# A sorted mixture of experts: the second half's indirect writes in four runs, the closing phase's gathers four at a time

## The chip, the cores and the metric

The kernel runs on one core of one Trainium2 chip. The metric is the device time of one execution in microseconds; the time before is the median of three runs.

## What is computed

The input x holds 8 batches of 256 tokens with 128 features, in float32. Four layers follow each other, each added to x after a layer norm: an attention with rotary positions, a transformer block, an attention whose scores come from a covariance, and the same transformer block again. The two blocks end in the mixture of experts that this change touches. Cut to that part:

```python
def moe_ff(x, w_gate, w1, b1, w2, b2):            # 2048 tokens of 128, 8 experts, top 2
    t = x.reshape(B * T, D)
    probs = softmax(t @ w_gate)
    tw, ti = top_k(probs, 2)
    tw = tw / sum(tw)
    for e in range(8):
        we = sum(where(ti == e, tw, 0))
        h = gelu(t @ w1[e] + b1[e]) @ w2[e] + b2[e]   # 128 -> 512 -> 128
        out = out + we[:, None] * h

def ffn(x, ...):
    h = x + attention(layer_norm(x, ln1), ...)
    return h + moe_ff(layer_norm(h, ln2), ...)

x = x + attn_a(layernorm(x)); x = x + ffn(layernorm(x))
x = x + attn_b(layernorm(x)); x = x + ffn(layernorm(x))
```

## The kernel before

The program is written engine by engine; each engine runs its instructions in the order in which they are written and waits on semaphores for the others. The four layers form two phases (`ph` 0 and 1): an attention layer, a transformer block's attention, and then that block's mixture. Within a phase the batches go through the attention stages in a software pipeline of steps.

The mixture computes only the experts that were chosen. The 2048 tokens are split into two halves of four batches. In a half there are 1024 tokens with two choices each, so 16 groups of 128 rows (`GROUPS` = 16). VectorE ranks them (`sort_rows`) so that rows of one expert stand together, each expert padded to whole tiles of 128 rows, and there are `NTL` = 23 tiles in a half, 46 in a phase (`NAT`). The steps of one half are these:

- POOL writes the normed tokens into a buffer in memory in sorted order: `scatter`, sixteen indirect DMAs of 128 rows, line 1560. They need the places from `sort_rows`.
- SP loads the sorted rows back, four tiles at a time (`load_x`, line 384). The first of these loads in a half waits for all sixteen writes. SP also loads each tile's expert weights (`load_w`, line 395), in one queue with the loads of rows.
- TensorE turns the rows (line 695), multiplies them by the first weights (line 707), ScalarE applies the GELU (line 951), TensorE multiplies by the second weights (line 720).
- VectorE copies each tile's result out of PSUM (`evacuate`, line 1312, once for each tile in order), which counts up the semaphore `evacuated`. ScalarE issues the store of each tile to a second buffer in memory (`store`, line 962).
- POOL gathers the results back into token order, again 128 rows for each indirect DMA (`gather`, line 1578), four for each batch, and VectorE adds them into x with their weights (`combine`, line 1323).

The two halves run one after the other on TensorE, tiles 0 to 22 and 23 to 45. The last batches of the second half finish their attention late, so its gate and its sort are done in between the first half's tiles: the sort behind tile 10. Directly behind it POOL, which has nothing else to do then, issues the second half's sixteen writes without waits between them.

The gathers of a half may start when all stores of that half have landed. In phase 0 they are spread over the next layer's steps. In phase 1 nothing follows, and the first half's gathers run beside the second half's tiles: gather x of batch b waits until tile NTL + 2 + 4b + x has been copied (`evacuated`), so one gather follows each tile from tile 25 on. The combines of these four batches stand on VectorE behind tiles 32, 36, 40 and 44. The second half's sixteen gathers close the kernel. All gathers share eight buffers (`NYG`), so each also waits until the one eight before it has been combined.

`need(engine, event, ph, i)` makes an engine wait until the i-th item of that phase, counted from 0, is done.

Of the kernel before, what the change touches and what calls it, by code (L numbers as in the profile page):

```python
# [15 lines left out]
TT = T // P  # L16
# [24 lines left out]
NTL = (GROUPS * P + E * (P - 1)) // P  # L41
# [2 lines left out]
LAG = 4  # L44
NXG, NW, NGB, NY, NYG = 2, 7, 5, 6, 8
XG = 4
GROUP = [(half * NTL + i, min(XG, NTL - i)) for half in range(2) for i in range(0, NTL, XG)]
NGRP = len(GROUP)
GROUP_OF = {first: q for q, (first, _) in enumerate(GROUP)}

# [27 lines left out]
def need(eng, event, layer, b, k=None):  # L78
    v = event.after(layer, b, k)
    if v > 0:  # L80
        eng.wait_ge(event.sem, v)
# [35 lines left out]
def build(nc, d, out):  # L117
    ctx = ExitStack()
    with ctx:
        def sb(name, shape, dt=F32):  # L120
            return ctx.enter_context(nc.sbuf_tensor(name, shape, dt))
# [7 lines left out]
        def sem(name):  # L129
            return ctx.enter_context(nc.semaphore(name))  # L130
# [57 lines left out]
        UT = sb("UT", [P, T])  # L188
        XT = sb("XT", [P, NXG, XG, D])
        XTT = sb("XTT", [P, 2, XG, P])  # L190
        Yb = sb("Yb", [P, NY, D])
# [107 lines left out]
        evacuated = BlockEvent(sem("evacuated"), 1, NAT)  # L299
# [31 lines left out]
        def group_at(at):  # L331

            return GROUP_OF.get(at + XG + 2) if at % NTL + XG + 2 < NTL else None

        def group_of(at):

            q = max(q for q, (first, _) in enumerate(GROUP) if first <= at)
            return q, at - GROUP[q][0]

# [9 lines left out]
        def _(sp):  # L349
# [27 lines left out]
            def load_x(ph, q):  # L377

                half, i = divmod(GROUP[q][0], NTL)
                n, k = GROUP[q][1], (ph * NGRP + q) % NXG  # L380
                if i == 0:
                    sp.wait_ge(scattered[half], 16 * GROUPS * (ph + 1))
                need(sp, x_turned, ph, q - NXG)
                sp.dma_start(XT[:, k, 0:n, :],
                             sorted_u[half][i * P:(i + n) * P, :].rearrange("(j p) d -> p j d", p=P)).then_inc(x_in[k], 16)
# [11 lines left out]
            for ph in range(2):  # L397
# [10 lines left out]
                for at in range(NAT):  # L408
                    if at + NW < NAT:
                        load_w(ph, at + NW)  # L410
                    if group_at(at - 1) is not None and group_at(at - 1) % (NGRP // 2) < NGRP // 2 - NXG:
                        load_x(ph, group_at(at - 1) + NXG)
                    if at == NTL - XG - 1:
                        for q in range(NGRP // 2, NGRP // 2 + 2 * NXG):
# [976 lines left out]
        def _(pool):  # L1391
# [158 lines left out]
            def scatter(ph, half):  # L1550

                need(pool, sorted_, ph, half, 10)
                need(pool, u_ready, 2 * ph + 1, HB * half + HB - 1, 6)
                if ph:
                    need(pool, x_turned, ph - 1, (half + 1) * NGRP // 2 - 1)
                else:
                    pool.wait_ge(zeroed, 2 * 16)
                for n in range(GROUPS):
                    b, t = divmod(half * HB * TT + n // 2, TT)
                    g.indirect_dma_start(sorted_u[half][:, :],  # L1560
                                         bass.IndirectOffsetOnAxis(ap=SLOT[:, half, n:n + 1], axis=0),
                                         U[:, b, t, :], None).then_inc(scattered[half], 16)

            def gather(ph, b, parts=range(2 * TT)):

                half = b // HB
                if b % HB == 0 and 0 in parts:
                    stored = ph * NAT + NTL * half + NTL
                    for k in range(NY):
                        pool.wait_ge(y_out[k], 16 * len(range(k, stored, NY)))  # L1570
                for x in parts:
                    n = (ph * NB + b) * 2 * TT + x
                    if ph and half == 0:
                        need(pool, evacuated, ph, NTL + 2 + b * 2 * TT + x)
                    if n >= NYG:
                        pool.wait_ge(mixed.sem, n - NYG + 1)
                    at = (b % HB) * 2 * TT + x
                    g.indirect_dma_start(Yg[:, n % NYG], None, sorted_y[half][:, :],  # L1578
                                         bass.IndirectOffsetOnAxis(ap=SLOT[:, half, at:at + 1], axis=0)).then_inc(
                        y_in[n % NYG], 16)  # L1580
# [26 lines left out]
            def step(u, t, a, m, n, p):  # L1607
                early = (t and LAYERS[t[0]] == "rope") or (n and LAYERS[n[0]] == "rope") or (3, 0) in (n, p)
                if early and p:
                    norm(*p)  # L1610
                fetched = p and p[0] == 2 and 0 < p[1] < NB - 1
                if u:
                    close(*u)
                if fetched:
                    gather(0, p[1] + 1, range(0, 1))
                if n:
                    if n == (3, 0):
                        clear_cov()
                    stack_k(*n)
                if fetched:  # L1620
                    gather(0, p[1] + 1, range(1, 2))
                if t:
                    unrope(*t)
                if n:
                    stack_q(*n)
                    stack_v(*n)
                if fetched:
                    gather(0, p[1] + 1, range(2, 3))
                if p and not early:
                    norm(*p)  # L1630
                if fetched:
                    gather(0, p[1] + 1, range(3, 4))

            for ph in range(2):
                for s in range(STEPS):
                    if ph == 0 and s == 2:
                        g.tensor_scalar(w_o["rope"][:], w_o["rope"][:], -1.0, None, ALU.mult).then_inc(ready_pool, 1)
                        prepare_ffn()
                    if ph == 0 and s == 5:
                        split_ffn()  # L1640
                    if ph == 0 and s == 7:
                        split_cov()
                    if ph and s == 0:
                        gather(0, 0)
                    step(*sequences(ph, s))
                    if ph and s == 0:
                        gather(0, 1)
                    if s == STEPS - DRAIN - 1:
                        scatter(ph, 0)
                    if s == STEPS - 1:  # L1650
                        scatter(ph, 1)
# [66 lines left out]
```

## Time and profile before

| | |
|---|---|
| median of 3 runs | 859.79 us (858.49 to 860.79) |
| the profiled execution | 862.72 us |
| its span on the core | 860.9 us |
| TensorE busy (matmuls) | 761.5 us, 88% |
| VectorE busy | 544.6 us, 63% |
| ScalarE busy | 542.7 us, 63% |
| GpSimd (POOL) busy | 484.1 us, 56% |
| indirect writes (line 1560) | 64 x 972 ns, 62.2 us |
| gathers (line 1578) | 64 x 972 ns, 62.2 us |

All engines run at once, so the shares don't add up, and an engine's idle time costs something only where another waits for it. What ends the time is read from the chain: from the last instruction back to what released it, again and again. Its shares of the span are given by engine and by line. A timeline gives each instruction's start and duration, and in brackets how long its engine was idle before it and what ended that.

### The profile page before, as it was taken

The page shows a single profiled execution, that of the slowest core. Times are in us where ns is not written, and L with a number is a line of the kernel's source. Part 1 is how long each engine was busy: PE and PEld are TensorE (multiplying, and loading weights), DVE is VectorE, ACT ScalarE, POOL GpSimd, SP SyncE. Part 2 cuts the span into 40 slices and gives each one's busy share as a digit, 9 for nine tenths or more (in the row PEclk, how much of TensorE's full clock was granted, in tenths as well). Part 3 has the DMA queues.
Part 4 walks back from the last instruction along what each step waited for, and adds up shares of the span by engine and source line. Part 5 has one row for each costly group of instructions (what it writes and reads, how often), then busy time and mean ns, then how long its engine had stood idle before and what let it go on. Part 6 is the DMA issues. An engine that isn't in the chain of part 4 may idle for free.

```text
span 860.9 us, 21301 instructions
## 1 busy us (share of the span) xinstructions
PE 761.5 (88%) x7166; PEld 545.7 (63%) x7166; DVE 544.6 (63%) x1370; ACT 542.7 (63%) x1264; POOL 484.1 (56%) x906
## 2 busy tenths in 40 slices
PE   1999999999999949987989999999999998998960
PEld 1755665666655539977975565666656545997960
DVE  5689998878898702212487887887888863131232
ACT  0377876887877727644546676778777862764630
POOL 6658678757773560615645664836677447042436
PEclk9999998999999969988999898999999975998995
DMA  9400000000000335665210000000000023565732
GB/s 273 127 3 2 3 2 3 3 3 3 3 3 2 98 101 163 178 183 165 81 40 14 17 16 8 3 3 3 3 3 3 3 65 122 145 189 158 239 111 70
DMA packets 57657, 56.29 MB, mean 65 GB/s; under 512 B 6856, under 2 KB 42448, under 8 KB 57552
## 3 DMA queue, kind: packets, MB, share of 16 engines
q1 hardware_dynamic: 39200, 39.13, 15.8%
q0 software_dynamic: 4096, 8.40, 3.1%
q10 hardware_dynamic: 14256, 7.41, 3.0%
q8 instruction: 61, 1.00, 0.5%
q14 instruction: 44, 0.36, 0.1%
HBM read 40.10 MB, written 14.29 MB: 63 GB/s over the span
## 4 chain that ended last, share of the span: by engine, by line
PE 48%; DVE 21%; POOL 15%; issue 8%; DMA 5%; ACT 2%; ACTq 0%; POOLq 0%; DVEq 0%
DVE M L1109 11%; PE bankO L466 10%; PE bankE L485 8%; POOL sorted_u L1560 7%; PE bankE L707 6%; PE bankE L439 6%; PE bankR L720 5%; POOL Yg L1578 3%; DVE QKV L1071 3%; PE bankR L452 2%; PE bankE L476 2%; PE bankR L506 2%; PE bankE L695 2%; DMA Yg<-sorted_y,SLOT 2%; PE bankR L536 1%
## 5 line engine op out<-in xcount | busy, mean ns | idle before, releaser
L1109 DVE TENSOR_REDUCE M<-bankR 128x2 f32<-128x512 f32 x512 | 326.5, 684 | 61.5 <-PE bankR L452 59.8
L834 ACT ACTIVATE Pr<-bankE 128x512 f32<-128x512 f32 x512 | 277.3, 595 | 112.6 <-PE bankE L439 110.3
L452 PE MATMUL bankR<-KQ 32*128 32x256 f32 x1024 | 171.2, 339 | 5.1 <-DVE M L1109 3.1
L466 PE MATMUL bankO<-Pr,Vx 128*32 128x256 f32 x2048 | 170.8, 407 | 0.5 <-ACT OT L828 0.3
L439 PEld LDWEIGHTS bankE<-KQ 32*128 32x128 f32 x1024 | 79.9, 190 | 97.2 <-issue 63.9
L439 PE MATMUL bankE<-KQ 32*128 32x256 f32 x1024 | 133.5, 338 | 0.0
L1312 DVE COPY Yb<-bankR 128x128 f32<-128x128 f32 x92 | 26.4, 290 | 159.8 <-PE bankR L720 157.7
L452 PEld LDWEIGHTS bankR<-KQ 32*128 32x128 f32 x1024 | 110.0, 191 | 17.1 <-DVE M L1109 12.7
L951 ACT ACTIVATE G<-bankE,W 128x128 f32<-128x128 f32 x368 | 100.8, 385 | 20.0 <-PE bankE L707 20.0
L1560 POOL DMA_INDIRECT sorted_u<-U,SLOT x64 | 62.2, 972 | 85.5 <-DVE past L1292 67.2
L707 PE MATMUL bankE<-XTT,W 128*128 128x128 f32 x736 | 105.1, 292 | 2.4 <-ACT G L951 1.8
L1578 POOL DMA_INDIRECT Yg<-sorted_y,SLOT x64 | 62.2, 972 | 75.4 <-DMA sorted_y<-Yb 32.7
L720 PE MATMUL bankR<-w,G 128*128 x736 | 98.2, 278 | 2.4 <-DVE Yb L1312 2.0
L707 PEld LDWEIGHTS bankE<-XTT,W 128*128 128x128 f32 x736 | 96.7, 207 | 5.5 <-issue 2.8
L720 PEld LDWEIGHTS bankR<-w,G 128*128 128x128 f32 x736 | 89.9, 193 | 3.9 <-issue 3.3
L828 ACT ACTIVATE KQ<-bankE 128x512 fp32r<-128x512 f32 x128 | 70.7, 604 | 24.6 <-PE bankE L485 24.1
L466 PEld LDWEIGHTS bankO<-Pr,Vx 128*32 128x32 f32 x2048 | 41.3, 110 | 36.6 <-issue 13.1
L942 ACT ACTIVATE XTT<-bankE,lncols 128x512 f32<-128x512 f32 (+1 forms) x24 | 18.3, 763 | 64.5 <-PE bankE L695 64.5
L1477 POOL CAST Kst<-QKV 128x512 fp32r<-128x512 f32 x24 | 15.7, 655 | 62.3 <-DVE QKV L1071 37.5
L1402 POOL TENSOR_SCALAR lnsmall<-meanvar 128x2 f32<-128x2 f32 x48 | 11.1, 231 | 65.7 <-DVE meanvar L1039 62.9
L1323 DVE SCALAR_TENSOR_TENSOR X<-Yg,SH,X 128x128 f32<-128x128 f32 x64 | 22.4, 362 | 36.0 <-DMA Yg<-sorted_y,SLOT 33.9
L485 PE MATMUL bankE<-ident_r,Kst 128*128 128x256 f32 (+1 forms) x256 | 41.1, 309 | 4.1 <-POOL Kst L1480 4.1
(169 smaller groups left out, 1144.2 us busy)
## 6 DMA issues: line engine op xcount, KB each, us to landing
W<-in_w1b SPq DMA_DIRECT2D x92, 258.0 KB, 3.1
sorted_y<-Yb ACTq DMA_DIRECT2D x92, 64.0 KB, 2.2
XT<-sorted_u SPq DMA_DIRECT2D x20, 256.0 KB
sorted_u<-Yg SPq DMA_DIRECT2D x2, 1472.0 KB, 9.9
KQ<-MT SPq DMA_DIRECT2D x128, 4.0 KB
X<-in_x SPq DMA_DIRECT2D x8, 128.0 KB, 7.5
sorted_u<-U,SLOT POOLq DMA_INDIRECT x64
Yg<-sorted_y,SLOT POOLq DMA_INDIRECT x64, 2.6
```

The lines of the kernel that those rows point to most:

```text
L439: k = mm(act_bank("S", layer, b, h)[:, z * T:z * T + T], KT[rows, kb, g, z * P:z * P + P], QT[rows, kb, g, :], start=True, stop=True)
L452: k = mm(dve_bank("raw", layer, b, h)[:, z * T:z * T + T], QT[rows, kb, g, z * P:z * P + P], KT[rows, kb, g, :], start=True, stop=True)
L466: k = mm(bankO[SL * j:SL * j + SL, cols], Vx[:, b % VB, kc, HG * g + j, :], Pr[:, g % 2, j, kc, :], start=(g % 2 == 0 and kc == 0), stop=( ...
L485: return mm(bank[:, i * P:i * P + n], src, ident_r[:, 0:n], start=True, stop=True)
L707: k = mm(act_bank("hid", ph, at)[:, c * P:c * P + P], W1[:, n % NW, c * P:c * P + P], XTT[:, (ph * NGRP + q) % 2, j, :], start=True, stop= ...
L720: k = mm(dve_bank("out", ph, at)[:, 0:D], G[:, (ph * NAT + at) % NGB, c, :], w2[:, bass.ds(e * FC + c, 1), :].rearrange("p o d -> p (o d)" ...
L828: return nc.scalar.activation(dst, src, ACT.Copy)
L834: nc.scalar.activation(Pr[:, (h // HG) % 2, h % HG], act_bank("S", layer, b, h).rearrange("p (k q) -> p k q", k=TT), ACT.Exp, scale=EXP_SC ...
L951: nc.scalar.activation(G[:, n % NGB, c, :], act_bank("hid", ph, at)[:, c * P:c * P + P], ACT.Gelu_apprx_tanh, bias=W1[:, n % NW, FF + c:FF ...
L1109: v.tensor_reduce(M[:, b % 2, :, h], dve_bank("raw", layer, b, h).rearrange("p (t k) -> p t k", t=TT), AX.X, ALU.max, negate=True).then_in ...
L1560: g.indirect_dma_start(sorted_u[half][:, :], bass.IndirectOffsetOnAxis(ap=SLOT[:, half, n:n + 1], axis=0), U[:, b, t, :], None).then_inc(s ...
L1578: g.indirect_dma_start(Yg[:, n % NYG], None, sorted_y[half][:, :], bass.IndirectOffsetOnAxis(ap=SLOT[:, half, at:at + 1], axis=0)).then_in ...
```

## The change

Two edits, both on POOL. In the second half's `scatter` (of both phases) a wait is put in front of the fifth, ninth and thirteenth write, for the copy of a tile of the first half. In phase 1 the gathers of the first half no longer wait for one tile each: the first of each batch's four waits for a tile, two further on than before, and the other three follow it.

```diff
+RUN = 4
@@ scatter(ph, half)
                 for n in range(GROUPS):
+                    if half and n and n % RUN == 0:
+                        need(pool, evacuated, ph, 10 + 3 * n // RUN)
                     b, t = divmod(half * HB * TT + n // 2, TT)
                     g.indirect_dma_start(sorted_u[half][:, :],
                                          bass.IndirectOffsetOnAxis(ap=SLOT[:, half, n:n + 1], axis=0),
@@ gather(ph, b, parts)
                 for x in parts:
                     n = (ph * NB + b) * 2 * TT + x
-                    if ph and half == 0:
-                        need(pool, evacuated, ph, NTL + 2 + b * 2 * TT + x)
+                    if ph and half == 0 and x % RUN == 0:
+                        need(pool, evacuated, ph, NTL + 4 + b * 2 * TT + x)
                     if n >= NYG:
                         pool.wait_ge(mixed.sem, n - NYG + 1)
```

## Rows read from the trace of the kernel before

**Rows 1.** The page: busy time of TensorE; the chain that ended last, by line.

```profile
PE 761.5 (88%) x7166; PEld 545.7 (63%) x7166; DVE 544.6 (63%) x1370; ACT 542.7 (63%) x1264; POOL 484.1 (56%) x906
...
DVE M L1109 11%; PE bankO L466 10%; PE bankE L485 8%; POOL sorted_u L1560 7%; PE bankE L707 6%; PE bankE L439 6%; PE bankR L720 5%; POOL Yg L1578 3%; DVE QKV L1071 3%; PE bankR L452 2%; PE bankE L476 2%; PE bankR L506 2%; PE bankE L695 2%; DMA Yg<-sorted_y,SLOT 2%; PE bankR L536 1%
```

**Rows 2.** Chain of waits, phase 0, between the halves: start us, us, what.

```profile
367.78 2.22 DMA sorted_u<-U,SLOT
370.01 2.80 DMA XT<-sorted_u
```

**Rows 3.** Timeline of TensorE, phase 0: start us, us, engine, line, operation [idle before].

```profile
372.86 1.97 PE L695 MATMUL bankE<-ident,XT 128*128 128x128 f32 x8 [4.28 <-DMA XT<-sorted_u]
```

**Rows 4.** Timeline of POOL, phase 0: writes 0, 8 and 12.

```profile
348.65 1.10 POOL L1560 DMA_INDIRECT sorted_u<-U,SLOT  x1 [30.85 <-DVE past L1292]
...
358.92 0.96 POOL L1560 DMA_INDIRECT sorted_u<-U,SLOT  x1 [0.31 <-issue]
...
363.99 0.96 POOL L1560 DMA_INDIRECT sorted_u<-U,SLOT  x1 [0.30 <-issue]
```

**Rows 5.** Timeline of VectorE, phase 0: copies of tiles 0, 13, 16 and 19.

```profile
323.58 0.29 DVE L1312 COPY Yb<-bankR 128x128 f32<-128x128 f32 x1 [19.53 <-PE bankR L720]
...
351.89 0.29 DVE L1312 COPY Yb<-bankR 128x128 f32<-128x128 f32 x1 [1.93 <-PE bankR L720]
...
358.86 0.29 DVE L1312 COPY Yb<-bankR 128x128 f32<-128x128 f32 x1 [1.29 <-PE bankR L720]
...
364.65 0.29 DVE L1312 COPY Yb<-bankR 128x128 f32<-128x128 f32 x1 [1.50 <-PE bankR L720]
```

**Rows 6.** Timeline of POOL, phase 1: writes 8 and 12.

```profile
771.61 0.96 POOL L1560 DMA_INDIRECT sorted_u<-U,SLOT  x1 [0.30 <-issue]
...
776.67 0.96 POOL L1560 DMA_INDIRECT sorted_u<-U,SLOT  x1 [0.30 <-issue]
```

**Rows 7.** Timeline of VectorE, phase 1: tiles 16, 19, 25, 26, 39; last combine.

```profile
771.56 0.29 DVE L1312 COPY Yb<-bankR 128x128 f32<-128x128 f32 x1 [1.29 <-PE bankR L720]
...
777.35 0.29 DVE L1312 COPY Yb<-bankR 128x128 f32<-128x128 f32 x1 [1.49 <-PE bankR L720]
...
797.42 0.29 DVE L1312 COPY Yb<-bankR 128x128 f32<-128x128 f32 x1 [1.50 <-PE bankR L720]
799.64 0.29 DVE L1312 COPY Yb<-bankR 128x128 f32<-128x128 f32 x1 [1.93 <-PE bankR L720]
...
824.07 0.29 DVE L1312 COPY Yb<-bankR 128x128 f32<-128x128 f32 x1 [1.50 <-PE bankR L720]
...
831.43 1.51 DVE L1323 SCALAR_TENSOR_TENSOR X<-Yg,SH,X 128x128 f32<-128x128 f32 x4
```

**Rows 8.** Timeline of POOL, phase 1: first two gathers, second closing gather.

```profile
798.60 0.99 POOL L1578 DMA_INDIRECT Yg<-sorted_y,SLOT  x1 [17.18 <-DVE Yb L1312]
800.21 0.96 POOL L1578 DMA_INDIRECT Yg<-sorted_y,SLOT  x1 [0.62 <-DVE Yb L1312]
...
838.20 0.95 POOL L1578 DMA_INDIRECT Yg<-sorted_y,SLOT  x1 [1.48 <-issue]
```

**Rows 9.** Line 1578, 798 to 828 us: idle time by releaser (us, times); landing.

```profile
  DVE Yb L1312: 30.7, 16
...
DMA to landing us min/median/max: 2.4/3.3/4.1
```

**Rows 10.** Stretches: length, busy of PE, PEld, DVE, ACT, POOL; granted clock, DMA.

```profile
372.86:381.43 8.57, 8.55 (x50) 7.87 (x51) 0.00 (x1) 4.55 (x14) 0.00 (x0) 0.71 0.65 183
785.47:793.85 8.38, 8.37 (x50) 7.89 (x51) 0.00 (x1) 4.23 (x13) 0.00 (x0) 0.68 0.66 181
...
726.70:736.19 9.49, 8.99 (x50) 8.37 (x51) 0.00 (x0) 6.11 (x17) 2.49 (x6) 0.67 0.32 91
...
349.40:365.60 16.20, 16.20 (x142) 15.57 (x140) 3.03 (x9) 10.20 (x35) 12.24 (x14) 1.00 0.60 169
```

## The prediction

> **What bounds the kernel now.** Read first the page's busy shares and its chain [rows 1]: TensorE is busy 88% of the span, yet the chain that ends last spends 7% of the span in the indirect writes of line 1560 and 3% in the gathers of line 1578. POOL is only 56% busy and still sits on that chain, so the question is where. The chain of waits in order of time answers it for the first phase [rows 2]: the last write of the second half starts at 367.78, lands 2.22 us later, and SP's load of the first sorted rows takes 2.80 from 370.01, which brings it to 372.81. TensorE's own timeline [rows 3] has the second half's first transpose at 372.86, after 4.28 us without work, released by that load. The reader is to see that nothing lies between these steps: the end of the sixteen writes sets when the second half begins, with no slack. POOL's timeline [rows 4] shows the writes themselves: the first at 348.65, then one every 1.265 us (0.96 busy and a gap of 0.30), with no wait among them. The second phase repeats it 412.7 us later [rows 6]: the ninth write at 771.61, the thirteenth at 776.67.
>
> **The change, part by part.**
>
> *Writes of the second half.* Three waits are added per phase, in front of writes 4, 8 and 12 (counted from 0). The index is 10 + 3n/4, so they ask for the copies of tiles 13, 16 and 19 of the first half. VectorE's timeline gives these [rows 5]; line 1312 runs once for each tile in order, the first row being tile 0, and the rows shown are tiles 0, 13, 16 and 19. They end at 351.89 + 0.29 = 352.18, 358.86 + 0.29 = 359.15 and 364.65 + 0.29 = 364.94.
>
> How long POOL takes from such a copy to its next indirect instruction: the gathers of the second phase already wait for these copies, one for each. The copy at 799.64 [rows 7] ends at 799.93 and its gather starts at 800.21 [rows 8], 0.27 to 0.28 later, and lasts 0.96, like a write that waits for nothing.
> - Write 4 starts four steps of 1.265 ahead of write 8, at 353.86; its tile was done at 352.18. Cost 0.
> - Write 8 starts at 358.92 [rows 4]; now 359.15 + 0.27 = 359.42. Held 0.50.
> - Write 12 could start, by the cadence, at 359.42 + 4 x 1.265 = 364.48, but its tile allows 364.94 + 0.27 = 365.21. It stood at 363.99, so 1.22 later, and the three behind it with it.
>
> The last write starts 1.22 later, and write, load and transpose follow it at the same distances. In the second phase tile 16 ends at 771.56 + 0.29 and tile 19 at 777.35 + 0.29 = 777.64 [rows 7]; write 8 moves from 771.61 to 772.12, and write 12 from 776.67 [rows 6] to 777.91, 1.24 later. Sum: 1.22 + 1.24 = 2.46 us.
>
> What is queued behind the waits: on POOL only the later writes and then the first gather of the half, which waits for stores that themselves come after the second half's start, so it moves along and adds nothing. On SP the loads of sorted rows wait for all sixteen writes, and the expert weights of tiles 26 and up stand behind these loads; they move by the same amount as TensorE's start. The first half's own tiles wait for none of this.
>
> Could the waiting buy something in the first half? From 349.40 to 365.60 TensorE is busy 16.20 of 16.20 us at a granted clock of 1.00, that is at 2.4 GHz [rows 10], while fourteen writes run beside it. There is no idle time there for the spacing to give back, so I enter 0.
>
> Bounds of what the trace doesn't show, a write behind a wait: from below, the release costs nothing, which gives 364.94 - 363.99 = 0.95 a phase, 1.9 in all. From above, POOL's first gather after a long idle [rows 8] starts 0.89 after the copy that ends at 797.42 + 0.29 = 797.71 [rows 7], and the first write after a long idle lasts 1.10 [rows 4], 0.14 more than the others: write 12 at 364.94 + 0.89 = 365.83, so 1.84, and 0.14 more for its own length, 1.98 a phase, 3.96 in all. I take 0.27, since these waits are shorter than 1 us, as those between the gathers are.
>
> *The clock at the second half's start.* After the hole TensorE is granted half of its clock for a while. The mean grant of the stretch from the first transpose to the first copy is 0.71 and 0.68 in the two second halves, 0.67 in a first half [rows 10]. With levels of 0.5 and 1.0 that is 58% of 8.57 us, 64% of 8.38 and 66% of 9.49 at 1.2 GHz: 5.0, 5.4 and 6.3 us. The hole grows from 4.28 to 5.5 us, and it drops the clock already, so I enter no further cost; the spread of 1.3 us at half speed is 0.65, which I keep as plus or minus 0.3 a phase.
>
> *Gathers of the second phase, first half's rows.* Twelve of sixteen waits go. Before, gather x of batch b waited for tile 25 + 4b + x; now all four wait for tile 27 + 4b and follow each other at 1.265 us. The third gather's old wait was for that same tile, so the row begins where the third began, and every gather starts later than before. Their users are the combines behind tiles 32, 36, 40 and 44. The tightest is the last, because tiles 42 to 44 come quickly: tile 39's copy ends at 824.07 + 0.29 = 824.36 [rows 7], the gathers start at 824.63, 825.90, 827.16 and 828.43, and at the slowest landing of these gathers, 4.1 us [rows 9], the last is there at 832.53. The four combines start at 831.43 and take 1.51, so the fourth starts near 832.59. It fits, barely at the slowest landing and by 0.9 us at the median of 3.3. Cost and gain 0: what hides the gathers is the second half's matmuls. If that cover goes, the copy of tile 45, which stands behind these combines on VectorE, is late, and with it the last store and the closing gathers. In the other batches the same five tiles lie between wait and use, none of them at the short pace of the half's end. A gain isn't there either: VectorE's copies wait for TensorE, not for POOL.
>
> The sum, on the profiled execution: 862.72 + 2.46 = 865.18 us (span 860.9 and 1.8 around it). That execution lies 2.9 above the median of the runs, 859.79. The difference carries over, not the level: 859.79 + 2.46 = 862.25.
>
> **Rivals.**
> 1. *The waits cost more than a gather's.* Every held wait wakes POOL as slowly as after a long idle: 3.96, so 863.8. For it: the first gather's 0.89 and the first write's 1.10. Against: of sixteen gathers that waited 30.7 us in all for these copies [rows 9], the first had 17.18 of it [rows 8], so the fifteen others waited 0.90 on average, release and dispatch included.
> 2. *The waits pass.* If the first half's tiles ran some 1.2 us earlier against the writes than in this profile, write 12 would not be held, and the change would do nothing: 859.8 to 861. Against: both phases show tile 19's copy behind the write by the same margin (0.95 and 0.97), and the sort that releases the first write sits in the same order as the tiles.
> 3. *The late half gets its clock back sooner, and the kernel is faster.* Place: the stretch of half-rate clock behind the hole. Price: the two second halves spend 5.0 + 5.4 = 10.4 us at the low level; all of that at full speed would give back 5.2, so 859.79 + 2.46 - 5.2 = 857.1. It decides from the point where the low level lasts 2.46 us less in each half, under 3 us. For it: a later start falls otherwise against whatever raises the clock. Against: none of the three starts in the rows has under 5.0.
> 4. *The last batch's gathers land late.* Four gathers at 1.265 us each share the queues, where one in 1.8 us or more went before; if that adds the 1.3 us of one more gather's turn to the slowest landing, 4.1, the last is there at 833.8, 1.2 behind its use: 859.79 + 2.46 + 1.2 = 863.5. Against: the median of 3.3 leaves 0.9 to spare, and the writes went at the same step without falling behind.
> 5. *The odd gap in the tail moves.* Ahead of the second closing gather lies 1.48 us instead of 0.30 [rows 8], charged to issue, on the chain. I don't know its cause. POOL's stream ahead of it gets shorter, and if the gap lands in the wait ahead of the closing gathers, 1.18 comes back: 861.1.
>
> A shorter landing would be a sixth: four writes in flight instead of a steady row. The last write lands after 2.22 [rows 2] although fifteen others went ahead at 1.265 us each, so there is no backlog to remove, and I give it no chance of its own. The Trainium skill, page "DMA: Bandwidth & Descriptors", section "Anatomy of one DMA — SWDGE (gpsimd) path", puts a fixed cost of about 2.0 us, most of it the write receipt, plus bytes over 436 GB/s on such a transfer: an estimate of 2.15 for 64 KB. By that rule spacing can't shorten it, and the sum stays 2.46; the trace's 2.22 agrees.
>
> **How the numbers follow.** Chances: forecast 0.66, more costly waits 0.10, waits that pass 0.12, clock 0.05, late gathers 0.04, tail gap 0.03. About 0.3% (2.6 us) is what a measurement of this kernel can tell from no change. The forecast of 2.46 lies just inside it, with a spread of 0.6 for the clock and of several tenths for the medians, so I split its 0.66 into 0.32 beyond the bound and 0.34 within. Slower: 0.32 + 0.10 + 0.04 = 0.46. Same: 0.34 + 0.12 + 0.03 = 0.49. Faster: 0.05. The range goes from the waits that pass (859.9) to somewhat above the costly waits (864.4); outside are the clock and the tails of the rest.
>
> **What would show it.** In the changed kernel's POOL timeline the fifth write of the second half starts as before, the ninth has some 0.8 us of idle ahead of it and the thirteenth about 1.0, both released by VectorE's copies. TensorE's hole ahead of the second half's transposes grows by 1.2 in each phase. The sixteen gathers stand in four rows with no wait inside a row, and VectorE's combines show no wait for them. Wrong would be: holes as long as before (rival 2), a shorter stretch of half clock (rival 3), combines waiting at tile 44 (rival 4), or a chain that no longer runs through the writes.

## The result and the profile after

Thirteen executions of each kernel side by side: 860.39 us before, 864.46 us after by the medians (858.49 to 863.79, and 862.05 to 869.4). The ratio is 1.0049 with a 95% interval of 1.0031 to 1.0067, so the kernel became slower by 2.7 to 5.8 us. The forecast was 862.25, its range ended at 864.4. Two later samples of the changed kernel, each beside executions of the kernel before, gave ratios of 1.0028 (1.0010 to 1.0046) and 1.0040 (1.0016 to 1.0063).

In what follows lines of the changed kernel are one to three higher than before: the writes are L1563, the gathers L1581, the copies L1313, the combines L1324.

The page of the changed kernel, busy shares and the chain by line:

```profile
PE 752.9 (87%) x7166; PEld 540.1 (63%) x7166; DVE 544.2 (63%) x1370; ACT 541.5 (63%) x1264; POOL 482.6 (56%) x906
...
DVE M L1110 12%; PE bankO L467 10%; PE bankE L708 8%; PE bankE L486 8%; PE bankR L721 7%; PE bankE L440 6%; POOL sorted_u L1563 4%; POOL Yg L1581 3%; PE bankR L453 3%; DVE QKV L1072 3%; PE bankE L477 2%; PE bankE L696 2%; PE bankR L507 2%; DMA XT<-sorted_u 1%; PE bankR L537 1%
```

Beside [rows 1] every engine has as many of the instructions counted here. TensorE is busy 8.6 us less in this profile, at a mean granted clock of 0.935 over the span instead of 0.928, and the span is still 1.8 us longer (862.7 against 860.9). The writes fall from 7% of the chain to 4%, and this is no gain: the chain now reaches the late writes through the tiles that they wait for, and leaves the early ones.

The timeline of POOL shows the places of the three waits in the first phase (writes 0, 4, 7, 8, 12 and 15) and of the last two in the second (writes 8 and 12):

```profile
348.80 1.10 POOL L1563 DMA_INDIRECT sorted_u<-U,SLOT  x1 [30.79 <-DVE past L1293]
...
353.99 0.96 POOL L1563 DMA_INDIRECT sorted_u<-U,SLOT  x1 [0.31 <-issue]
...
357.79 0.96 POOL L1563 DMA_INDIRECT sorted_u<-U,SLOT  x1 [0.31 <-issue]
359.57 0.96 POOL L1563 DMA_INDIRECT sorted_u<-U,SLOT  x1 [0.82 <-DVE Yb L1313]
...
365.37 0.96 POOL L1563 DMA_INDIRECT sorted_u<-U,SLOT  x1 [1.05 <-DVE Yb L1313]
...
369.15 0.96 POOL L1563 DMA_INDIRECT sorted_u<-U,SLOT  x1 [0.30 <-issue]
...
772.88 0.96 POOL L1563 DMA_INDIRECT sorted_u<-U,SLOT  x1 [0.83 <-DVE Yb L1313]
...
778.68 0.96 POOL L1563 DMA_INDIRECT sorted_u<-U,SLOT  x1 [1.06 <-DVE Yb L1313]
```

Write 8 has 0.82 of idle ahead of it and write 12 has 1.05, both ended by VectorE's copies; write 4 has the 0.31 of every write and doesn't wait. From the first write to the last it is 20.35 us; before it was 19.13 (348.65 to the start of the landing at 367.78, [rows 2, 4]).

TensorE's timeline shows the two holes between the halves:

```profile
374.30 1.97 PE L696 MATMUL bankE<-ident,XT 128*128 128x128 f32 x8 [5.58 <-DMA XT<-sorted_u]
...
787.50 1.97 PE L696 MATMUL bankE<-ident,XT 128*128 128x128 f32 x8 [5.47 <-DMA XT<-sorted_u]
```

The first answers to 4.28 in [rows 3], the second to this row of the kernel before:

```profile
785.47 1.97 PE L695 MATMUL bankE<-ident,XT 128*128 128x128 f32 x8 [4.19 <-DMA XT<-sorted_u]
```

The chain of waits shows what fills the first one, the old steps behind a copy:

```profile
364.80 0.30 DVE Yb L1313
365.10 0.27 issue
365.37 0.96 POOL sorted_u L1563
...
369.15 2.22 DMA sorted_u<-U,SLOT
371.38 2.87 DMA XT<-sorted_u
```

The gathers of the second phase, timeline of POOL, the last row of four and the second closing gather:

```profile
826.50 0.94 POOL L1581 DMA_INDIRECT Yg<-sorted_y,SLOT  x1 [2.79 <-DVE Yb L1313]
827.74 0.94 POOL L1581 DMA_INDIRECT Yg<-sorted_y,SLOT  x1 [0.30 <-issue]
828.99 0.94 POOL L1581 DMA_INDIRECT Yg<-sorted_y,SLOT  x1 [0.30 <-DVE X L1324]
830.24 0.95 POOL L1581 DMA_INDIRECT Yg<-sorted_y,SLOT  x1 [0.30 <-issue]
...
840.06 0.95 POOL L1581 DMA_INDIRECT Yg<-sorted_y,SLOT  x1 [1.49 <-issue]
```

And their users, timeline of VectorE: tile 39's copy, the last combines and the last tile's copy:

```profile
825.94 0.29 DVE L1313 COPY Yb<-bankR 128x128 f32<-128x128 f32 x1 [1.49 <-PE bankR L721]
...
833.29 1.52 DVE L1324 SCALAR_TENSOR_TENSOR X<-Yg,SH,X 128x128 f32<-128x128 f32 x4
834.73 0.28 DVE L1313 COPY Yb<-bankR 128x128 f32<-128x128 f32 x1
```

Four combines in 1.52, as in [rows 7]: nothing waits for the bunched gathers. Their last row starts 0.27 behind tile 39's copy (825.94 + 0.29 to 826.50) and runs at 1.25 us.

The stretches from the first transpose to the first copy of the second halves (length, busy time of each engine, granted clock):

```profile
374.30:382.63 8.33, 8.21 (x50) 7.49 (x51) 0.00 (x0) 4.66 (x15) 0.00 (x0) 0.74 0.66 187
787.50:795.71 8.21, 7.98 (x50) 7.31 (x51) 0.00 (x0) 4.70 (x15) 0.00 (x0) 0.75 0.64 186
```

The clock is half for 4.3 and 4.1 us (52% and 50%), somewhat less than in [rows 10], and the stretches are 0.24 and 0.17 shorter.

### The profile page after: what moved, and what is told of

Its sections match the earlier page's. It is cut to its first block, busy times and chain, and to the rows that moved or that the text cites. A ratio compares the mean times of both kernels' runs of the same rounds, so it can differ in the third digit from the quotient of the medians.

```text
span 862.7 us, 21289 instructions
## 1 busy us (share of the span) xinstructions
PE 752.9 (87%) x7166; PEld 540.1 (63%) x7166; DVE 544.2 (63%) x1370; ACT 541.5 (63%) x1264; POOL 482.6 (56%) x906
## 4 chain that ended last, share of the span: by engine, by line
PE 53%; DVE 22%; POOL 11%; issue 7%; DMA 5%; ACT 2%; ACTq 0%; POOLq 0%; DVEq 0%; SPq 0%
DVE M L1110 12%; PE bankO L467 10%; PE bankE L708 8%; PE bankE L486 8%; PE bankR L721 7%; PE bankE L440 6%; POOL sorted_u L1563 4%; POOL Yg L1581 3%; PE bankR L453 3%; DVE QKV L1072 3%; PE bankE L477 2%; PE bankE L696 2%; PE bankR L507 2%; DMA XT<-sorted_u 1%; PE bankR L537 1%
## 5 line engine op out<-in xcount | busy, mean ns | idle before, releaser
L467 PE MATMUL bankO<-Pr,Vx 128*32 128x256 f32 x2048 | 168.6, 402 | 0.5 <-ACT OT L829 0.2
L1313 DVE COPY Yb<-bankR 128x128 f32<-128x128 f32 x92 | 26.4, 290 | 169.1 <-PE bankR L721 165.1
L1563 POOL DMA_INDIRECT sorted_u<-U,SLOT x64 | 62.0, 969 | 88.2 <-DVE past L1293 67.4
L1581 POOL DMA_INDIRECT Yg<-sorted_y,SLOT x64 | 62.0, 969 | 74.5 <-DMA sorted_y<-Yb 50.9
L696 PE MATMUL bankE<-ident,XT 128*128 128x128 f32 x92 | 17.1, 327 | 34.1 <-DMA XT<-sorted_u 34.1
L1324 DVE SCALAR_TENSOR_TENSOR X<-Yg,SH,X 128x128 f32<-128x128 f32 x64 | 22.4, 362 | 35.0 <-DMA Yg<-sorted_y,SLOT 32.9
```

The costliest lines, as they stand in the source:

```text
L467: k = mm(bankO[SL * j:SL * j + SL, cols], Vx[:, b % VB, kc, HG * g + j, :], Pr[:, g % 2, j, kc, :], start=(g % 2 == 0 and kc == 0), stop=( ...
L1563: g.indirect_dma_start(sorted_u[half][:, :], bass.IndirectOffsetOnAxis(ap=SLOT[:, half, n:n + 1], axis=0), U[:, b, t, :], None).then_inc(s ...
```

## The experiments

Each sample compares whole times with the kernel before on the same chip. Beside it one profile of each kernel gives a sharper measure: the time from the first half's first copy to the second half's first copy, both of line 1312 or 1313, in either phase (before: 381.43 - 323.58 = 57.85, and 793.85 - 736.19 = 57.66). It holds the writes, the hole and the half clock, and nothing else that the change touches. The stretch column is the sum of both phases less 115.5, which is the mean of the three profiles with no held write (before, gathers only, waits that pass). These three give 115.1 to 115.9, so one entry is good to about 0.4. The medians column is the difference of two medians; the ratio is not that of these two medians, and for the same sample the two can lie up to 2 us apart.

| kernel | stretches, us | medians, us | ratio (95%) |
|---|---|---|---|
| the change, first sample | +2.1 | +4.07 | 1.0049 (1.0031 to 1.0067) |
| the change again | +2.9 | +1.43 | 1.0028 (1.0010 to 1.0046) |
| the change, third | +2.7 | +2.34 | 1.0040 (1.0016 to 1.0063) |
| writes only | +2.6 | +3.76 | 1.0047 (1.0028 to 1.0065) |
| gathers only | -0.4 | +0.83 | 1.0010 (0.9991 to 1.0028) |
| waits that pass | +0.4 | -1.16 | 0.9998 (0.9977 to 1.0020) |
| later waits | +7.2 | +7.96 | 1.0115 (1.0084 to 1.0145) |
| hold in phase 0 | +6.7 | +7.68 | 1.0084 (1.0062 to 1.0107) |
| hold in phase 1 | +6.4 | +6.99 | 1.0073 (1.0047 to 1.0099) |
| 32 idle matmuls | +3.5 | +3.64 | 1.0049 (1.0030 to 1.0068) |
| the change, 43 idle matmuls | +8.6 | +7.27 | 1.0091 (1.0068 to 1.0113) |
| 16 idle matmuls | -0.3 | -0.03 | 1.0005 (0.9983 to 1.0027) |
| sort one tile earlier | -5.9 | -5.75 | 0.9941 (0.9917 to 0.9964) |
| sort two tiles earlier | -10.1 | -10.05 | 0.9884 (0.9851 to 0.9918) |
| and weights ahead | -9.2 | -8.48 | 0.9907 (0.9875 to 0.9938) |

**Which part.** The change without its gather part, and without its write part.

```diff
# e1, against the changed kernel
-                    if ph and half == 0 and x % RUN == 0:
-                        need(pool, evacuated, ph, NTL + 4 + b * 2 * TT + x)
+                    if ph and half == 0:
+                        need(pool, evacuated, ph, NTL + 2 + b * 2 * TT + x)
# e2, against the changed kernel
-                    if half and n and n % RUN == 0:
-                        need(pool, evacuated, ph, 10 + 3 * n // RUN)
```

> Only the three waits of the second half's writes; the gathers wait as before. Theory A, the holds themselves (2.46 us by the forecast): about 2.5 us above the kernel before, and the missing 1.6 of the measured 4.1 is somewhere else. Theory B, the longer hole also makes TensorE's clock drop in more executions, or for longer: 4.1, all of it from the writes. Theory C, the bunched gathers cost the other 1.6: 2.5 here.

> Only the gathers of the second phase in rows of four; the writes go without waits, as before. Theories A and B: no difference, within 0.6 us, since the combines find their rows landed. Theory C: 1.6 us above the kernel before, with combines that wait behind tiles 36 to 44, or a last tile that is copied late.

The writes alone are as slow as the whole change: the cost is in the writes. The gathers alone can't be told from no change, but their interval, -0.8 to +2.4 us, still holds the 1.6 of theory C. It is the profile that speaks against theory C: no combine waits, and from tile 23's copy to tile 45's in the second phase it is 39.01 us, as in the kernel before.

**The waits without a hold.** Same instructions, on tiles that are done in time. In this run and in the next ones with waits, the gathers wait as in the kernel before.

```diff
-                        need(pool, evacuated, ph, 10 + 3 * n // RUN)
+                        need(pool, evacuated, ph, 11 + n // 2)
```

> Writes only, with the three waits on tiles 13, 15 and 17, whose copies end before the writes behind them would start: the wait instructions are there and hold nothing. Theory A and B: no difference, within 0.6 us, and the rows of writes at 1.265 us as before. If the instructions themselves cost something (a slower start of each row, a code load): up to the missing 1.6.

No difference is measured (-2.0 to +1.7 us), and no gap over 0.31 stands in the row of writes. An added wait instruction that finds its semaphore raised lengthens nothing in the row; the cost is the holding.

**More holding.** Waits on tiles 13, 17 and 20.

```diff
-                        need(pool, evacuated, ph, 10 + 3 * n // RUN)
+                        need(pool, evacuated, ph, (13, 17, 20)[n // RUN - 1])
```

> Writes only, with the waits put on tiles 13, 17 and 20 instead of 13, 16 and 19 (gathers as before). By the tiles' times in the kernel before, write 12 then starts at 367.12 + 0.27 = 367.39 instead of 363.99: 3.4 us later in each phase, 6.8 in all. Theory A, the holds alone, at one us for one: 6.8. Theory B, a fixed extra for a longer hole (clock or something else): 6.8 + 1.6 = 8.4. Theory D, every us of delay costs 1.65 us: 11.

The stretches grow by 7.2 and the medians by 7.96; the ratio is 9.9 us, with an interval of 7.2 to 12.5. It holds the 8.4 of theory B and the 11 of theory D, while the 6.8 of theory A lies just below it, and the 7.2 that the stretches measured lies at its end. By the whole time this run leans against A; it doesn't separate B from D.

**The change again, twice.**

> The changed kernel again, for a second sample beside the others of this call. Theory A with a first sample that fell high: 2.5. Theory B or D: 4.1 again.

> The changed kernel once more. The stretch from the first half's first copy to the second half's first copy grew by 1.26 us a phase on average in three profiles with the change's waits (2.5 in all), while the two samples of the whole time so far say 4.2 and 2.0 by their means. Theory A, holds alone and samples that scatter: 2 to 3. Theory B, something outside that stretch adds 1.6: 4 again.

1.43 and 2.34 by the medians beside the first 4.07, their mean is 2.6; by the ratios 2.4 and 3.4 beside the first 4.2, mean 3.4. The stretches in the four profiles with the change's waits grew by 2.1 to 2.9.

**One phase at a time, with a hold that is long enough to see.** Waits on tiles 15, 19 and 22, in phase 0 alone (`not ph`) or in phase 1 alone (`ph`).

```diff
-                    if half and n and n % RUN == 0:
-                        need(pool, evacuated, ph, 10 + 3 * n // RUN)
+                    if half and not ph and n and n % RUN == 0:
+                        need(pool, evacuated, ph, (15, 19, 22)[n // RUN - 1])
```

> Writes only, waits in phase 0 alone and on later tiles (15, 19, 22): by the tiles' times of the kernel before, write 8 waits for tile 19 until 365.21 and write 12 follows it at 370.27 instead of 363.99, so the second half starts 6.3 us later, once. Theory A: 6.3 us of the whole time. Theory B, an extra behind the late start in the attention that follows phase 0: 8 or more.

> The same in phase 1 alone, where only the second half, its stores and the closing gathers follow, and those took the same time in every profile so far: 6.3 by theory A and by theory B. More than 7.5 would mean that an extra comes with the wait itself.

POOL's timeline of the first of them, writes 4, 8, 12 and 15, and TensorE's hole in both (its first phase, the other's second):

```profile
355.08 0.95 POOL L1563 DMA_INDIRECT sorted_u<-U,SLOT  x1 [2.83 <-DVE Yb L1313]
...
363.94 0.96 POOL L1563 DMA_INDIRECT sorted_u<-U,SLOT  x1 [4.12 <-DVE Yb L1313]
...
368.99 0.96 POOL L1563 DMA_INDIRECT sorted_u<-U,SLOT  x1 [0.31 <-issue]
...
372.78 0.96 POOL L1563 DMA_INDIRECT sorted_u<-U,SLOT  x1 [0.30 <-issue]
```

```profile
377.96 1.97 PE L696 MATMUL bankE<-ident,XT 128*128 128x128 f32 x8 [10.67 <-DMA XT<-sorted_u]
```

```profile
790.93 1.97 PE L696 MATMUL bankE<-ident,XT 128*128 128x128 f32 x8 [10.54 <-DMA XT<-sorted_u]
```

The holes grow by 6.3 to 6.4, and the whole time by 7.7 and 7.0 by the medians, with intervals of 5.3 to 9.2 and 4.1 to 8.5 us. Both hold the 6.3 of theory A, and both also hold theory B's 8; the 10.4 that theory D's 1.65 a us would make of 6.3 lies outside both. What speaks against theory B is that the profiles have no place for an extra: behind the held start in phase 0 it is 353.66 us to the first copy of phase 1 (before 354.76), and behind the one in phase 1 it is 67.15 to the end of the span (before 67.05). So far as the profiles show, one us of delay of the last write costs one us of the kernel, in both phases.

**The clock in the hole.** Matmuls that compute nothing of use keep TensorE at work between the halves: 32 on the kernel before, 43 on the changed one, and, once these had run over, 16 on the kernel before.

```diff
                 for half in range(2):
+                    if half:
+                        for _ in range(16):
+                            mm(bankO[:, 0:P], ident[:], ident[:], start=True, stop=True)
                     turn_x(ph, half * NGRP // 2)
```

> The kernel before, with 32 matmuls that compute nothing of use (identity by identity into a free PSUM bank) in the hole between the two halves of each phase, some 3.6 us of the 4.3, so that TensorE's clock should not drop there. If the clock drops in every hole of every execution: 10.4 us at half speed come back as 5.2 us, so 5 us under the kernel before. Theory B, with some holes of the kernel before escaping the drop: 3 to 4 us under it. If the second half doesn't start on TensorE's clock but on weights or stores: under 1 us.

> The changed kernel, with 43 such matmuls (4.8 us of a hole of 5.5). Theory A: it stands 2.5 us above the kernel before with its own 32 matmuls, as without them plus or minus noise. Theory B: the clock is out of the game in both, so the difference shrinks from 4.1 to 2.5. Theory C: it stays at 4.1.

> The kernel before with 16 idle matmuls in each hole between the halves, 3.6 us of 4.3 this time (32 took 7.2 and ran over the hole's end). Price of the clock there as the third rival has it: 5.2 us under the kernel before. By the runs with too many such matmuls, where the stretch from the transposes to the first copy took 7.4 instead of 8.5 us and then waited for the weights of the fourth tile: 1.1 a phase, 2.2 in all.

The first two missed: each of these float32 matmuls stands in the trace as two records, not one, so 32 of them took 7.3 us (64 records) and delayed the start that they should have prepared. They say nothing on the theories. With 16 the timeline of TensorE in the first phase reads:

```profile
366.77 3.74 PE L791 MATMUL bankO<-ident 128*128 128x128 f32 x32
372.27 1.42 PE L695 MATMUL bankE<-ident,XT 128*128 128x128 f32 x8 [1.76 <-DMA XT<-sorted_u]
...
377.67 1.16 PE L707 MATMUL bankE<-XTT,W 128*128 128x128 f32 x8 [0.92 <-DMA W<-in_w1b]
```

The transposes take 1.42 instead of 1.97 and the granted clock of the stretch behind them is 1.00 (7.48 us in the first phase, 7.77 in the second), so the clock did stay up. These stretches are 1.09 and 0.61 shorter than in [rows 10], with a wait of 0.92 and 1.20 for the fourth tile's weights in them. The second phase's rows:

```profile
783.59 0.66 PE L695 MATMUL bankE<-ident,XT 128*128 128x128 f32 x4 [1.03 <-DMA XT<-sorted_u]
...
789.26 1.16 PE L707 MATMUL bankE<-XTT,W 128*128 128x128 f32 x8 [1.20 <-DMA W<-in_w1b]
```

But the idle matmuls did a second thing. Counted from the half's first copy, the transposes start 1.08 us later than before in the first phase and 0.32 in the second, although the idle matmuls had ended 1.76 and 1.03 earlier. The chain of waits shows where: the last write, issued at the same step as ever, landed later than the 2.22 of [rows 2].

```profile
366.08 3.10 DMA sorted_u<-U,SLOT
...
778.15 2.65 DMA sorted_u<-U,SLOT
```

In each of these two landings the DMA view has one transfer of an instruction queue (`q8 instruction: 1, 0.02, 2.2%`: one packet, 0.02 MB) that the kernel before and the changed one don't have there. That the added matmuls moved it there, and that it holds the write up, is likely but not shown by a run of its own. So in the first phase nothing is left of the clock: the first copy follows the first half's last by 12.77 us, before by 12.82.

**The other direction.** If the last write sets the second half's start, an earlier sort must give time back. The gate, ranks and sort of the last batches move up in the order of the first half's tiles: first the weights, ranks and sort by one tile, then all of it by up to two, and then, added to that, SP's loads of sorted rows behind three more tiles' weights.

```diff
# e11, against the kernel before, in words; TensorE, ScalarE and VectorE alike
-  drain: turns behind tiles 1 and 4, gates 4 and 6, weights 8, ranks and totals 9, sort 10
+  drain: turns behind tiles 0 and 2, gates 2 and 4, weights 6, ranks and totals 7, sort 8
# e8 moves only weights, ranks and sort, to 7, 8 and 9
# e12, added to e11
-                    if at == NTL - XG - 1:
+                    if at == NTL - 2:
```

> The kernel before with the second half's weights, ranks and sort each one tile earlier in the first half (behind tiles 7, 8 and 9 instead of 8, 9 and 10), so that the sixteen writes start about one tile, 1.8 to 2.0 us, earlier. If the last write sets the second half's start, the hole of 4.3 us shrinks by as much in each phase: 3.6 to 4 us under the kernel before. If something else stands close behind the writes (weights, stores), less than 2.

> The kernel before with the last batches' gate, ranks and sort moved two tiles ahead in the first half (turns behind tiles 0 and 2, gate behind 2 and 4, weights behind 6, ranks behind 7 and 8). The writes start 4.3 us earlier, the hole of 4.3 closes, and TensorE's clock stays up: if the writes set the start, 8 to 10 us under the kernel before. If the moved steps stall the first half's tiles for as long: no gain.

> The same, and SP issues its loads of the second half's sorted rows three tiles later in its order, so that the weights of tiles 26 to 28 are issued ahead of them and not behind. With the hole closed the fourth tile's weights are next late (1.1 us of waiting in the run with the sort one tile earlier): 1 to 2 us under the run with the sort alone, 10 to 12 under the kernel before.

The sort one tile earlier gives 5.75 us by the medians (3.1 to 7.2 by the ratio) where 3.6 to 4 were expected. The holes shrink by 2.1 and 2.0 as expected, but the stretches from the first transpose to the first copy are also 0.85 and 0.46 shorter, at a granted clock of 1.00 and 0.78 instead of 0.71 and 0.68. The sort two tiles earlier is 1.2% faster than the kernel before, the lowest median of all. Its first write of the second half starts 20.65 us behind the first tile's copy instead of 25.07, and TensorE's timeline has next to no hole left, but a new wait:

```profile
367.58 0.66 PE L695 MATMUL bankE<-ident,XT 128*128 128x128 f32 x4 [0.42 <-DMA XT<-sorted_u]
368.39 0.65 PE L695 MATMUL bankE<-ident,XT 128*128 128x128 f32 x4 [0.16 <-DMA XT<-sorted_u]
...
373.23 1.16 PE L707 MATMUL bankE<-XTT,W 128*128 128x128 f32 x8 [1.19 <-DMA W<-in_w1b]
```

With the weights ahead of the rows that wait is gone, but TensorE now waits for the rows instead, 1.42 in the first phase and 2.03 in the second. The second phase's row, and the landing of the last write in both phases:

```profile
777.04 1.45 PE L695 MATMUL bankE<-ident,XT 128*128 128x128 f32 x8 [2.03 <-DMA XT<-sorted_u]
```

```profile
359.35 3.58 DMA sorted_u<-U,SLOT
...
770.15 3.87 DMA sorted_u<-U,SLOT
```

It lands after 3.58 and 3.87 instead of 2.22, in stretches in which 0.48 and 0.55 MB go through the queue that carries the weights; in the kernel before nothing does there. The forecast of another 1 to 2 us under the earlier sort didn't come: the stretches are 0.9 longer than without this step, and the medians can't be told apart. What the weights gave the rows took.

## Why the prediction was right and wrong

*The step that failed* is the last but one, how the numbers follow. It set the forecast of 2.46 on the median of three runs, 859.79, and allowed "several tenths for the medians". Single executions scatter by 1.4 us (standard deviation of the thirteen of before) to 2.0 in the later samples; a median of three of these is uncertain by about 1 us (1.25 x 1.4 / 1.73), and thirteen put the kernel before at 860.39. The same scatter lies in the 4.07 that was measured, whose interval of 2.7 to 5.8 begins just above the forecast's 2.46. Of the 2.21 between 862.25 and 864.46, 0.60 are the level and 1.61 the difference; how much of the 1.61 is scatter stays open (below). The term for the medians should have been 1 us at either end, for the level and for the difference each. With it the range would have held 864.46, which it missed by 0.06.

*What bounds the kernel*: right. Moved later, the last write moves the end with it (one phase at a time, 6.3 us held, 7.7 and 7.0 measured, 6.3 inside both intervals); moved earlier by the sort it gives back 5.75 and 10.05.

*Write 8 held 0.50, write 12 held 1.22*: right to a few hundredths. Idle times of 0.8 and 1.0 were named, 0.82 and 1.05 are there, and 0.27 is the time from copy to write. The last write came 1.22 later in the first phase (20.35 against 19.13) and 1.25 in the second (778.68 - 762.11 for write 12, against 776.67 - 761.35). The hole was to be 5.5 and is 5.58 and 5.47. The sum of 2.46 answers to 2.1 to 2.9 in the stretches of four profiles. The last write still lands after 2.22. The Trainium skill, page "DMA: Bandwidth & Descriptors", section "Anatomy of one DMA — SWDGE (gpsimd) path", gives such a transfer a fixed cost of about 2.0 us that scales with nothing; the unchanged 2.22 agrees. Beside other transfers the same write took longer, 2.65 to 3.87 in the runs with 16 idle matmuls and with the weights ahead.

*Nothing to gain in the first half, gathers at 0*: right so far as it can be measured. Gathers alone give 1.0010 (0.9991 to 1.0028), the combines show no wait, and the time from tile 23's copy to tile 45's in the second phase is 39.01 before and 39.02 after (795.71 to 834.73).

*The rivals.* Waits as dear as after a long idle (3.96): the measured median fits, the mechanism doesn't, since the waits were released after 0.27. Nor was its price that of a long idle: the first write starts 0.03 behind its release after 30.85 us of idle (last section). Waits that pass: tried apart, they cost nothing that can be measured, but these don't pass. Late gathers and the tail's gap: not seen, the last combines wait for nothing, and the gap of 1.48 is still there as 1.49, at the same gather. The clock: its price of 5.2 us was wrong. The changed kernel did get its clock back sooner by about a us a phase, for 0.24 and 0.17 us of shorter stretch. The idle matmuls kept it up altogether, and the stretches shrank by 1.70 in both phases together, not by 5.2; 2.12 of the difference is the fourth tile's wait for its weights, which are next late. The whole time with them stayed, at a ratio of 1.0005 (0.9983 to 1.0027), because the rows also came 1.40 later in sum. The prediction counted what half clock takes from the matmuls and didn't ask what stands behind them.

What stays open: the four samples with the change's waits lie above the kernel before by 2.9 us on average by the medians and by 3.5 by the ratios, the stretches by 2.6. Each ratio is good to 1.5 to 2.0 us, so their mean to about 0.9 (an estimate, if the samples are independent), and 2.6 lies at the edge of that. The profiles show no place for more: the span without the two stretches is 741.9 to 748.2 us in the seven with a held write and 745.0 to 747.5 in the three without. Its scatter of some us also hides a small cost, so up to about 1 us beside the holds is neither shown nor excluded.

## What to carry to other kernels

Where a run of transfers ends on the chain with no slack, a wait inside the run costs what it holds, one for one, and pacing it has value only if something beside it was waiting. A wait's cost can be read ahead of time, by setting the cadence against the times of the events it waits for; here that was right to 0.1 us a phase. Before a change of a few tenths of a per cent is forecast, the scatter of single executions belongs in the range, and before a stall is priced, the next late thing behind it has to be found: here weights behind the clock, and rows behind the weights. An experiment that fills a gap can also move something else into it, so the steps ahead of the gap are worth reading again; with the 16 idle matmuls the landing ahead of it had grown. The better move was to start the run earlier, 4.4 us earlier in each phase for 10 us in all.

## What the runs showed of the hardware

How long POOL takes from the end of its wait to its next indirect instruction doesn't follow from how long it had idled. It took 0.27 to 0.28 us from copy to write after 0.8 to 4.1 us of idle, and 0.89 from copy to the second phase's first gather after 17 us [rows 8]. Yet the first write of the second half starts 0.03 us behind VectorE's last step after 30.85 us, and the first closing gather starts 0.73 behind the landing of the last store after 8.40. Chain of waits, kernel before:

```profile
348.36 0.27 DVE past L1292
348.62 0.03 issue
348.65 1.10 POOL sorted_u L1560
...
835.04 0.03 POOLq L1576
835.07 0.70 issue
835.77 0.95 POOL Yg L1578
```

What sets it apart from case to case isn't shown. The greater length of a row's first write isn't the idle's either: 1.10 after 26 to 32 us of idle, but also 1.23 and 1.12 in the first halves of the kernel before, after 2.2 us.

The last of the second half's writes landed after 2.2 us in every profile without added matmuls in which the sort stood where it was or one tile earlier. It took 2.65 and 3.10 with one instruction transfer beside it (16 idle matmuls), and 3.58 and 3.87 beside the 0.48 and 0.55 MB of weights.

A hole of about 2.2 us behind the earlier sort (one tile) left the granted clock of the following stretch (a mean over its two levels, 0.5 and 1.0) at 1.00 in the first phase and at 0.78 in the second. Holes of 4.1 to 10.7 us, with nothing running in them, left it at 0.64 to 0.80 in every profile, and behind the holes of 10.5 and 10.7 us the stretch was about as long (8.42 and 8.46 us) as behind those of about 4.2 in the kernel before (8.38 and 8.57).
